# One integer clip pass in place of two, and a seven-slot ring for the residual x, in a gated cross-attention and quantised FFN block

### Which function is being tuned?

```python
def _act_fake_quant(x, clip_factor):
    scale = jax.nn.sigmoid(clip_factor) * jnp.max(jnp.abs(x)) / QMAX      # QMAX = 127
    return jnp.clip(_ste_round(x / scale), -QMAX - 1.0, QMAX) * scale
...
xq = _act_fake_quant(x, clip_x[0])
gate = jnp.einsum('bsh,ih->bsi', xq, _weight_fake_quant(w_gate))
up = jnp.einsum('bsh,ih->bsi', xq, _weight_fake_quant(w_up))
h = _act_fake_quant(jax.nn.silu(gate) * up, clip_down[0])
return jnp.einsum('bsi,hi->bsh', h, _weight_fake_quant(w_down))
...
x = x + jnp.tanh(g_ffn[0]) * _L0_ffn_ref(_layernorm(x, axis=-1), ...)
```

### Which lines change?

The rounding by MAGIC is replaced by a write of 16-bit integers. In the down stage ScalarE's L482 only scales, and writes an int16 tile into the first half of the bytes that the f32 tile took (h_int, in rows of 128 integers); one DVE pass takes maximum and minimum and writes bf16. quantise_x does the same: xu becomes an int16 tile, and L798 is gone.

The scale's reciprocal now releases ScalarE (hscale_ready), and the multiplication of scol comes behind it under a semaphore of its own, for which DVE waits ahead of its first output.

The residual's x gets seven slots (xres): the three of xt, and four in xqT, whose two halves are free when the gate and up products of block 6 and of block 7 are done (up_done 77 and 88). Four loads are issued ahead of the loop over outputs, and in turn n the load of n + 4 stands ahead of the store of n - 2. From n = 7 on, a load waits until the residual of n - 7 has been computed.

```diff
+        h_int = big[:, :].bitcast(i16).rearrange("p (s i j r) -> p s i j r", s=SLOTS, i=IC, j=4)
...
-        xu = aux[:, 3584:4608].rearrange("p (s c) -> p s c", s=2)
+        xu = aux[:, 3584:4096].bitcast(i16).rearrange("p (s c) -> p s c", s=2)
+        xres = [aux[:, c:c + D] for c in (3072, 2048, 2560, 0, 512, 1024, 1536)]
...
+            def residual_in(n):
+                rb, j = order2[n // 4], n % 4
+                if n < 3:
+                    sp.wait_ge(xu_ready, TILES - 2 + n)
+                elif n < XSLOT:
+                    sp.wait_ge(up_done, IC * (RB - 1 if n < 5 else RB))
+                else:
+                    sp.wait_ge(x1_ready, n - XSLOT + 1)
+                sp.dma_start(xres[n % XSLOT], x_rows[(4 * rb + j) * P:(4 * rb + j + 1) * P, :])\
+                  .then_inc(xr_in[n % XSLOT], 16)
+
+            AHEAD = 4
+            for n in range(AHEAD):
+                residual_in(n)
             for n in range(TILES):
                 q, j = n // 4, n % 4
                 rb = order2[q]
-                m = TILES + n
-                sp.wait_ge(x1_ready, n - 2) if n >= 3 else sp.wait_ge(xu_ready, TILES - 2 + n)
-                sp.dma_start(xt[:, m % 3, :], x_rows[(4 * rb + j) * P:(4 * rb + j + 1) * P, :])\
-                  .then_inc(xt_in[m % 3], 16)
+                if n + AHEAD < TILES:
+                    residual_in(n + AHEAD)
                 if n >= 2:
                     store_out(sp, n - 2)
...
-                nc.scalar.activation(part, part, ACT.Copy, scale=gmax[:, 3:4], bias=MAGIC).then_inc(hu_ready, 1)
+                nc.scalar.activation(h_int[:, slot2[q], :, j, 0:P], part, ACT.Copy, scale=gmax[:, 3:4]).then_inc(hu_ready, 1)
...
-                act.wait_ge(xt_in[m % 3], 16 * (m // 3 + 1))
+                act.wait_ge(xr_in[n % XSLOT], 16 * (n // XSLOT + 1))
...
-                link(v.reciprocal(gmax[:, 3:4], gmax[:, 2:3]))
+                scaled = v.reciprocal(gmax[:, 3:4], gmax[:, 2:3])
+                if c:
+                    scaled.then_inc(hscale_ready, 1)
+                else:
+                    link(scaled)
...
-                link(v.tensor_scalar(xu[:, n % 2, :], xu[:, n % 2, :], MAGIC, MAGIC + QMAX, ALU.add, ALU.min))
                 if n >= 2:
                     dve.wait_ge(xq_transposed, n - 1)
-                v.tensor_scalar(xq[:, n % 2, :], xu[:, n % 2, :], MAGIC - QMAX - 1.0, MAGIC, ALU.max, ALU.subtract)\
+                v.tensor_scalar(xq[:, n % 2, :], xu[:, n % 2, :], -QMAX - 1.0, QMAX, ALU.max, ALU.min)\
                  .then_inc(xq_ready, 1)
...
-            v.tensor_scalar(scol, scol, gmax[:, 2:3], tg[:, 1:2], ALU.mult, ALU.mult).then_inc(hscale_ready, 1)
-            dve.wait_ge(hscale_ready, 1)
-
-
-            def clip_low(q, j):
+            v.tensor_scalar(scol, scol, gmax[:, 2:3], tg[:, 1:2], ALU.mult, ALU.mult).then_inc(scol_scaled, 1)
+
+            def clip_h(q, j):
 
                 rows = slice(j * P, (j + 1) * P)
                 dve.wait_ge(hu_ready, 4 * q + j + 1)
                 if q >= 2:
                     dve.wait_ge(down_done, 4 * (q - 2) + j + 1)
-                v.tensor_scalar(hq[:, q % 2, :, rows], h_slots[:, slot2[q], :, rows], MAGIC - QMAX - 1.0, MAGIC,
-                                ALU.max, ALU.subtract).then_inc(hq_low, 1)
-
-            def clip_high(q, j):
-
-                rows = slice(j * P, (j + 1) * P)
-                dve.wait_ge(hq_low, 4 * q + j + 1)
-                v.tensor_scalar(hq[:, q % 2, :, rows], hq[:, q % 2, :, rows], QMAX, None, ALU.min)\
-                 .then_inc(hq_ready, 1)
+                v.tensor_scalar(hq[:, q % 2, :, rows], h_int[:, slot2[q], :, j, 0:P], -QMAX - 1.0, QMAX,
+                                ALU.max, ALU.min).then_inc(hq_ready, 1)
 
             for j in range(4):
-                clip_low(0, j)
-                clip_high(0, j)
+                clip_h(0, j)
+            dve.wait_ge(scol_scaled, 1)
             for q in range(RB):
                 for j in range(4):
                     n = 4 * q + j
                     if q + 1 < RB:
-                        clip_low(q + 1, j)
+                        clip_h(q + 1, j)
                     dve.wait_ge(down_done, n + 1)
                     if n >= 3:
                         dve.wait_ge(out_stored[n % 3], 16 * (n // 3))
                     v.tensor_tensor(y[:, n % 3, :], bank(n % 6), scol, ALU.mult).then_inc(y_scaled, 1)
-                    if q + 1 < RB:
-                        clip_high(q + 1, j)
                     dve.wait_ge(y_scaled, n + 1)
                     dve.wait_ge(x1_ready, n + 1)
                     v.tensor_tensor(y[:, n % 3, :], y[:, n % 3, :], x1[:, n % 4, :], ALU.add).then_inc(y_ready, 1)
```

More of the change, by code:

```diff
@@ L10, in flamingo_gated_block @@
     i32 = mybir.dt.int32
+    i16 = mybir.dt.int16
     ALU = mybir.AluOpType
@@ L31, in flamingo_gated_block @@
     MAGIC = 12582912.0
+    XSLOT = 7
     PIECES = B * EC * T
@@ L164, in flamingo_gated_block @@
         x1_ready = sem("x1_ready")
-        hq_low = sem("hq_low")
+        scol_scaled = sem("scol_scaled")
         hq_ready = sem("hq_ready")
+        xr_in = [sem(f"xr_in{k}") for k in range(XSLOT)]
         h_loaded = [sem(f"h_loaded{k}") for k in range(SPILLED)]
@@ L481, in scale_h @@
                 part = h_slots[:, slot2[q], :, j * P:(j + 1) * P]
-                nc.scalar.activation(part, part, ACT.Copy, scale=gmax[:, 3:4], bias=MAGIC).then_inc(hu_ready, 1)
+                nc.scalar.activation(h_int[:, slot2[q], :, j, 0:P], part, ACT.Copy, scale=gmax[:, 3:4]).then_inc(hu_ready, 1)
             def residual(n):
-                m = TILES + n
                 rb, j = order2[n // 4], n % 4
                 g = 4 * rb + j
-                act.wait_ge(xt_in[m % 3], 16 * (m // 3 + 1))
+                act.wait_ge(xr_in[n % XSLOT], 16 * (n // XSLOT + 1))
                 if n >= 4:
                     act.wait_ge(y_ready, n - 3)
-                nc.scalar.activation(x1[:, n % 4, :], xt[:, m % 3, :], ACT.Identity, bias=resB[:, g:g + 1],
+                nc.scalar.activation(x1[:, n % 4, :], xres[n % XSLOT], ACT.Identity, bias=resB[:, g:g + 1],
                                      scale=resA[:, g:g + 1]).then_inc(x1_ready, 1)
```

### What does the profiler show before the change?

One profiled execution on the slowest core, in us unless ns is written; L12 is line 12 of the kernel. 1 busy time (PEld: TensorE's weight loads), 2 busy tenths in 40 slices (PEclk: granted clock), 3 DMA queues, 4 the chain that ended last, 5 costly groups with the idle time before them and its releaser, 6 DMA issues.

```text
span 1439.6 us, 16283 instructions
## 1 busy us (share of the span) xinstructions
PE 1084.2 (75%) x6764; PEld 354.1 (25%) x6787; DVE 1171.1 (81%) x1423; ACT 1261.1 (88%) x479; POOL 11.6 (1%) x28
## 2 busy tenths in 40 slices
PE   5787778678767877678677866776667649999797
PEld 3422112212212221112112211221111134444343
DVE  6588888887899797788977788778777478998888
ACT  2799999899999999999999999999999735565666
POOL 3000000000000000000000000000000000000000
PEclk9889889989998999899989988998888869999999
DMA  6000011100011000000000001000000013421286
GB/s 213 16 0 15 15 44 59 52 22 1 22 38 37 17 21 1 0 0 1 18 18 21 1 21 42 0 1 1 1 0 0 0 44 117 147 60 30 93 296 218
DMA packets 29742, 61.41 MB, mean 43 GB/s; under 512 B 3643, under 2 KB 5707, under 8 KB 29669
## 3 DMA queue, kind: packets, MB, share of 16 engines
q1 hardware_dynamic: 29093, 60.37, 12.8%
q0 software_dynamic: 576, 0.01, 0.0%
HBM read 46.20 MB, written 14.16 MB: 42 GB/s over the span
## 4 chain that ended last, share of the span: by engine, by line
ACT 62%; PE 20%; DVE 12%; DMA 3%; issue 3%; SPq 0%; DVEq 0%; ACTq 0%
ACT big L424 61%; PE ps L1037 8%; PE ps L885 6%; PE ps L939 4%; DVE big L612 4%; DMA aux<-in_x_dram 3%; DVE wgu L837 1%; DVE big L819 1%; DVE aux L863 1%; ACT big L482 1%; DVE bn L550 1%; DVE block_sums L655 0%; DVE aux L649 0%; PE ps L1003 0%; PE ps L1017 0%
## 5 line engine op out<-in xcount | busy, mean ns | idle before, releaser
L424 ACT ACTIVATE big<-big 128x6144 f32<-128x6144 f32 x204 | 1062.9, 5299 | 21.1 <-DVE big L612 21.0
L612 DVE TENSOR_SCALAR big<-big,atxt 128x2048 f32<-128x2048 f32 x610 | 756.2, 1281 | 184.6 <-PE ps L939 183.6
L939 PE MATMUL ps<-big,wslide 128*32 128x512 f32 x4928 | 675.5, 687 | 287.5 <-ACT big L424 283.4
L939 PEld LDWEIGHTS ps<-big,wslide 128*32 128x32 f32 x4928 | 153.3, 120 | 767.7 <-ACT big L424 442.1
L1037 PE MATMUL ps<-aux,wgu 128*128 128x512 bf16 x664 | 151.4, 382 | 0.9
L885 PE MATMUL ps<-big,aux 128*128 128x512 f32 x256 | 125.9, 637 | 2.8 <-ACT big L384 2.8
L469 ACT ACTIVATE aux<-ps,sgux 128x512 f32<-128x512 f32 x88 | 60.0, 686 | 60.4 <-PE ps L1037 55.5
L1055 PE MATMUL ps<-wd,wgu 128*128 128x512 bf16 x345 | 79.9, 386 | 9.1 <-DVE wgu L844 8.5
L1037 PEld LDWEIGHTS ps<-aux,wgu 128*128 128x128 bf16 x680 | 65.6, 98 | 75.0 <-issue 2.2
L819 DVE SCALAR_TENSOR_TENSOR big<-ps,sgux,aux 128x512 f32<-128x512 f32 x88 | 65.8, 747 | 17.0 <-PE ps L1037 8.4
L885 PEld LDWEIGHTS ps<-big,aux 128*128 128x128 f32 x256 | 49.3, 203 | 82.0 <-issue 79.0
(11 more groups left out here) (138 smaller groups left out, 398.0 us busy)
## 6 DMA issues: line engine op xcount, KB each, us to landing
aux<-in_x_dram SPq DMA_DIRECT2D x96, 256.0 KB, 2.8
out_dram<-aux SPq DMA_DIRECT2D x32, 256.0 KB, 2.7
hidden_spill<-big SPq DMA_DIRECT2D x6, 768.0 KB, 6.0
big<-hidden_spill SPq DMA_DIRECT2D x6, 768.0 KB, 6.7
wgu<-in_x_dram SPq DMA_DIRECT2D x11, 256.0 KB, 8.5
aux<-in_L_ffn_w_gate_dram SPq DMA_DIRECT2D x11, 256.0 KB, 2.7
aux<-in_L_ffn_w_up_dram SPq DMA_DIRECT2D x11, 256.0 KB, 2.9
aux<-in_L_ffn_w_down_dram SPq DMA_DIRECT2D x4, 704.0 KB, 4.2
```

What stands on the lines that cost most here:

```text
L424: nc.scalar.activation(ring[:, at:at + n, :], ring[:, at:at + n, :], ACT.Tanh).then_inc(tanh_done, 1)
L612: v.tensor_scalar(ring[:, p % RING, :], feat[:, ph % 2, :], atxt[:, e, bt * T + t:bt * T + t + 1], None, ALU.add).then_inc(sums_ready, 1)
L939: last = mm(bank(k)[32 * part:32 * part + 32, :], wslide[:, e, 31 - g:63 - g], ring[:, p % RING, part * 512:(part + 1) * 512], start=(e == ...
```

### How fast was the old version?

| what | us |
|---|---|
| median of three runs | 1439.63 |
| the three runs | 1429.75, 1439.63, 1441.90 |
| the profiled execution | 1441.46 |
| its span, first to last instruction | 1439.6 |
| attention, to | 1168 |
| gate and up, from 1168 to | 1341 |
| scale, down and stores, from 1341 to | 1439.6 |

### Did it help?

Run time went down by 1.4%.

The changed kernel takes 1415.9 us in the median of four runs (1414.2 to 1418.2) beside 1439.0 for the kernel before; the ratio is 0.9855, with an interval from 0.981 to 0.990. A second comparison gave 1423.3 beside 1440.6, 0.988 (0.985 to 0.991). So it is faster, by 1.2 to 1.5%, and by more than the 0.99% forecast.

What follows compares the result with a forecast made beforehand. The down stage was taken as limited by DVE and, in between, late x, with attention untouched. Down 11.2 plus gate and up 3.0 gave 14.2 us off 1439.6: 1425.4 us, 0.99% less, range 1418 to 1434.

Steps and rivals of the forecast that it cites:

- (f): Down stage, residual x loads: issued some 15 us before need, so ScalarE's 24.1 us of idling go, not added again.
- term for gate and up: Quantising x, first tile and first row block: one DVE pass fewer saves 3.0 us, between 0 and 3.5.
- (a): Start of the down stage: ScalarE, released by the reciprocal, begins its first pass 0.58 us earlier.
- (b): First clip of the down stage: one integer pass of 0.55 us replaces two taking 1.55, so PE starts at 1346.30.
- rival 1: Down stage: integer pass read unpacked at 1.76 us, DVE step near 2.8, result 1437; chance 0.07, 0.05 more for 0.95 us.
- (c): PE's run in the down stage: first tile 4.60 us, then 31 at 2.36; PE's end gains 7.5 us.
- (d): Tail of the down stage: only tile 31 is left behind PE's end, together 4.1 us; the end comes at 1428.4.
- (e): ScalarE's scaling pass in the down stage: writing 2-byte integers stays at 1.454 us, unchanged.
- rival 4: Down stage: ScalarE's integer conversion at half rate, 2.91 us a pass, result 1457; chance 0.03.
- (g): Down-stage steps with spilled blocks: DMA falls 1.5 to 3.5 us behind, buffers absorb it, loss zero.
- rival 2: Down-stage spilled steps: DMA becomes the bound at 295 GB/s, up to 1435 us; chance 0.15 for a loss over 3 us.
- rival 3: Gate and up: gives nothing, 1428.4, or its opposite, clock stays up and 1.85 us more return, 1423.6; chance 0.10 each.

Runs made afterwards that it cites:

- late release: The changed kernel with ScalarE released only behind the multiplication of scol, as before; one execution of 1423.6 us, down part 85.2 us.
- one float pass: The changed kernel with h written as f32 with MAGIC and one float pass on DVE, no lower clip; one execution of 1425.0 us, down part 85.1.
- the integers alone: The changed kernel with the old ring of three and old turn of loads for the residual's x; median 1424.3 us, ratio 0.989.
- later cuts: The kernel before with the stores of the spilled blocks two turns later in SP's order; one execution of 1438.2 us, gate and up 168.1.
- both edits and the later cuts: The changed kernel with unread matmuls ahead of the FFN and the down part, and spilled-block stores two turns later; median 1411.3 us, ratio 0.983.
- the slow passes and the late start alone: The kernel before with only the seven-slot ring and its loads ahead; median 1431.8 us, ratio 0.994, down part 87.7 us.

### Why was the prediction right, and where it was off?

The direction was right, and so were the mechanisms of the down part but for late x in (f). The forecast of 14.2 us fell short of the 16.5 of the two parts, by its term for gate and up. Taken from 1439.6, 16.5 us give 1423.1, within the range; the first median of 1415.9 is below it because of the 6.7 us ahead of the first mark, which I had put at zero and can't attribute.

(a), (b) The start: PE was to start 1.58 us earlier behind the reciprocal, and did, by 2.03: the clip took 553 ns (forecast 0.55), and it started 1.50 us behind ScalarE's first pass where L837 had started 1.93 behind it. The prediction had kept the 1.93. All kernels with two clip passes show 1.92 or 1.93 and all with one pass 1.50 or 1.51, the one on f32 and the one with the late release among them; why is open. The integer is read as fast as bf16; rival 1 fell. That its width would matter little was not in my text, and the run with one float pass shows it.

(c) PE's pace: 31 tiles at 2.36 and DVE and ScalarE below it; measured 2.37 without one stop. The slow start was kept at 4.60 us. These are the 12 slow loads of before, of which the last belongs to tile 1 already, so the sum is 0.2 us long there. After, it was 14 loads in 5.5 us (1333.60 to 1339.09), which costs 2 x 0.215 = 0.43 us. It differs from kernel to kernel (9 to 14 loads). The 0.45 us too little at the start and the 0.43 too little here cancel, and that 11.0 comes so near to 11.2 is luck to that extent.

(d) The tail: forecast 4.1 us from PE's end, with 2.46 behind the last add; measured 4.0 (PE's last matmul ends at 1412.43), with 2.5 behind the add.

(e) ScalarE's integers cost nothing; rival 4 fell.

(f) The x loads are on time but for three waits of 2.8 us in all, which hold nothing up. But the reason I gave is wrong: that the down stage is limited "in between, by late x", as a cause of its own. It is one only while DVE has no spare time: the integers alone, with x late 12 times, lose 1.1 us. I had written that the 24.1 us are not added again, and had not asked what each half would give by itself; 8.2 and 9.8 against 11.0 answers it.

(g) DMA behind PE in the spilled steps. The queues after, from 1348 to 1386 us:

```profile
DMA packets 5226, 12.94 MB, mean 340 GB/s; under 512 B 578, under 2 KB 578, under 8 KB 5223
...
out_dram<-aux SPq DMA_DIRECT2D x14, 256.0 KB, 5.4
```

340 GB/s, inside the 339 to 356 on which the term rested. The median from issue to landing of a store was 5.4 us, near the 5.7 that were allowed. The 2.7 of the earlier trace rows is the median over the whole kernel before; in its own steps with spilled blocks (1362.95 to 1410.4 us) it was 3.4, so less was free than the 3 us of the prediction. DVE waited 7.5 us in five places. PE never stopped, as forecast: DVE stands behind PE's lead there, and rival 2 fell. The Trainium skill puts what HBM gives one core at about 358 GB/s (DMA: Bandwidth & Descriptors, Where 436 GB/s comes from). The mean of 340 lies below that figure, but it is no ceiling here: this core moved 382 GB/s from 1349.9 to 1353.7 us, and the kernel before 402 from 1202.5 to 1206.3. Nor would a transfer at that rate have to hold the kernel up, since three buffers of y and six banks lay between.

**Gate and up** is the term that was mis-sized: 3.0 forecast, 5.5 measured. The step that failed reads "this DMA and all behind it move up by 2.75, and PE's wait shrinks by tile 9's own 0.55". The first cut moved up by 2.1 us. The wait did not shrink, it went, and the clock's dip with it. Both sides of that wait had moved, and differently: in the kernel before, tile 8's transposition came 2.9 us behind the first cut, as DVE was the limit there; after, it comes 4.1 us behind it, as DVE is early and PE is the limit. PE wants tile 9 after 16 more matmuls, so 6.6 us behind the cut before and 7.8 after. Tile 9's last pass ended 9.0 us behind the cut before and 7.6 after (0.8 of it from the landing of x, 0.6 from the pass). The need came later and the tile earlier, and they crossed. The kernel before with later cuts prices it: 4.6 us, near the 2.3 of the wait and the 1.85 that my rival 3 had as its upward case (with a chance of 0.10). I had both numbers, and took the wait as fixed but for 0.55. The 1.85 was a little large, as 16 matmuls take 3.62 us in such a row at the full clock and not 3.45.

**What stays open.** Why PE's clock comes back after 9, 12, 13 or 14 loads of the first down tile was not tried. That attention's 9 us of scatter has nothing to do with the change is supported by the second comparison and by the two profiles of the changed kernel, not shown by a run; in the first comparison, and in the one of the kernel with both edits and the later cuts, some 6 us of the difference to the kernel before lie there. The later cuts, the one float pass on h and the late release rest on one execution each.

### What carries over to other kernels?

Two delays on one engine that the buffers can absorb one at a time can cost far more when they meet: here 2.7 us with the slow passes and the late start alone, 1.1 with late x alone, 11.0 of 96 us with all of it. Try each edit by itself before paying for both. When an engine becomes faster ahead of a wait, ask on both sides of the wait who is the limit afterwards: the wait can vanish rather than move. And before shortening a pass, look at PE's clock behind every gap of a few microseconds: matmuls that nobody reads, in a free bank, gave 5.3 us here.

### What did the runs show of the hardware?

PE's clock fell to its lower level (0.43 us a matmul of 512 columns, 0.215 at the higher) after 5.5 us in which it had one short transposition (granted clock 0.50 behind it), and after a wait of 2.3 us within gate and up (0.50 from 1209.5 to 1212.2 us in the kernel before); it stayed at 1.00 through the down part's start when unread matmuls left no gap over 0.7 us. ScalarE writes 16-bit integers as fast as f32 (1456 and 1454 ns for 1408 elements), and VectorE reads them as fast as bf16 (553 and 549 ns), against 952 for f32. The second agrees with the rule that the prediction takes from the Trainium skill (VectorE: DVE Perf Modes, What auto-detection actually checks), which speaks of 16-bit tensors and not of their kind.
